# Second relational layer of a graph block: products of rounded parts, gate by tanh, node tiles and first queries at other places

## The diff under test

- The second layer's relations, root and node projection become products of rounded parts in three passes. A panel is rounded into a ring of three buffers, and the subtraction is written over the panel itself. The mix behind the first gate and the relu behind the root write the rounded parts of their results.
- The node projection ahead of a gate covers the first 128 nodes; the rest is laid into the gate, in the mix lane (both gates).
- A quarter of the alpha product, the second half of its outputs from the nodes, is also in the mix lane inside the gate; its sum is added when the rest is drained, and the sigmoid follows.
- The first queries of a gate are rounded, split and moved behind the root, not behind the node projection.
- The gate uses tanh: the query tensor is halved at the start, and each batch's sum gets the sum of its halved queries added.
- Splitting a panel is one subtraction and not six, except where a panel list asks for six pieces. The gelus of the feed-forward network are drained one by one.

```diff
+    pieces = 1
...
-        for c in range(KC):
-            cut = slice(c * COLS, (c + 1) * COLS)
+        n = 6 * COLS // self.pieces
+        for c in range(self.pieces):
+            cut = slice(c * n, (c + 1) * n)
             ins = pool.tensor_tensor(self.low[:, cut], self.load.ap[:, cut], self.high[:, cut], ALU.subtract)
...
+class SplitInPlace(SplitPanel):
+
+    def __init__(self, lane, k, panel, ring):
+        self.load = lane.panel(k.panel[panel])
+        self.high, self.low, self.before = ring.take(self), ring.lows[self.load.which], None
+        self.free = ring.free(self)
+        self.high_ready, self.ready = lane.mark("A"), lane.mark("P")
+
+    @property
+    def used(self):
+        return self.load.freed
+
+    @used.setter
+    def used(self, mark):
+        self.load.freed = mark
+
+    def round(self, act):
+        for user in self.free:
+            act.wait_ge(*(user.used if isinstance(user, SplitInPlace) else user).at)
+        super().round(act)
+
+
+class HighRing:
+
+    def __init__(self, highs, lows, free):
+        self.aps, self.lows, self.users, self.n = highs, lows, list(free), 0
+
+    def take(self, user):
+        return self.aps[self.n % len(self.aps)]
+
+    def free(self, user):
+        i = self.n % len(self.aps)
+        self.n += 1
+        before, self.users[i] = self.users[i], [user]
+        return before
...
+                if self.parts:
+                    mm = three_passes(pe, ps, [part[:, c, t * P:(t + 1) * P] for part in self.x],
+                                      [part[:, c, :] for part in w], start, stop)
+                else:
+                    mm = pe.matmul(ps, self.x[:, c, t * P:(t + 1) * P], w[:, c, :], start=start, stop=stop)
...
+class GateQueries(Stage):
+
+    time = 0.0
+
+    def __init__(self, lane, qg, parts, stacks, arrived, after=()):
+        super().__init__(lane)
+        self.qg, self.after = qg, after
+        self.high, self.low = parts
+        self.high_bytes, self.low_bytes = self.high.bitcast(F32), self.low.bitcast(F32)
+        self.stacks = [s.rearrange("p (h d) -> p h d", h=2).bitcast(F32) for s in stacks]
+        self.arrived = arrived
+        self.rounded, self.split = lane.mark("A"), lane.mark("V")
+
+    def a(self, act):
+        wait_all(act, self.after)
+        act.activation(self.high, self.qg[:, 0, :], ACT.Copy).then_inc(*self.rounded.by)
+        yield 0.0
+
+    def v(self, dve):
+        wait_all(dve, self.after)
+        dve.wait_ge(*self.rounded.at)
+        dve.tensor_tensor(self.low, self.qg[:, 0, :], self.high, ALU.subtract).then_inc(*self.split.by)
+        yield 0.0
+
+    def s(self, sp):
+        wait_all(sp, self.after)
+        sp.wait_ge(*self.split.at)
+        for b in range(2):
+            GateSum.move_queries(sp, self.stacks[b], self.high_bytes, self.low_bytes, b, self.arrived[b][0])
...
+        if i == 0:
+            wait_all(dve, self.nodes_used)
...
-                               tile.ps.rearrange("p (n l) -> p n l", l=LH), ACT.Sigmoid).then_inc(*tile.drained.by)
+                               tile.ps.rearrange("p (n l) -> p n l", l=LH), ACT.Tanh, scale=0.5).then_inc(*tile.drained.by)
...
+    def shift(self, dve, b):
+
+        x = self.out[:, :, b * NB:(b + 1) * NB]
+        dve.wait_ge(*self.summed[b * KC + KC - 1].at)
+        dve.tensor_tensor(x, x, self.query_sums[:, :, b:b + 1].to_broadcast([P, KC, NB]), ALU.add).then_inc(
+            *self.shifted[b].by)
...
+class SplitLow(Stage):
...
+        wait_all(dve, self.after)
+        for c, mark in enumerate(self.ready):
+            dve.wait_ge(*mark.at)
+            ins = dve.tensor_tensor(self.low[:, c, :], self.x[:, c, :], self.high[:, c, :], ALU.subtract)
+        ins.then_inc(*self.done.by)
...
+    def order(self):
+
+        first, late = len(self.ready), range(len(self.ready), KC)
+        if not self.parts:
+            return [(self.late, c) for c in late]
+        return [(self.rounded, c) for c in range(first)] + [(self.late, first)] + [
+            turn for c in late[1:] for turn in ((self.late, c), (self.rounded, c - 1))] + [(self.rounded, KC - 1)]
+
+    def a(self, act):
+        for what, c in self.order():
+            if what is self.late:
+                act.wait_ge(*self.summed[c - len(self.ready)].at)
+                act.activation(self.out[:, c, :], self.out[:, c, :], ACT.Sigmoid,
+                               bias=self.k.col("bq", c)).then_inc(*self.late[c].by)
+            else:
+                act.wait_ge(*self.mixed[c].at)
+                act.activation(self.parts[0][:, c, :], self.out[:, c, :], ACT.Copy).then_inc(*self.rounded[c].by)
+        yield self.time
...
+        def rgcn(hT, panels_at, bias, after, gather_after, parts=None):
+            n = len(gates)
+
+            def relu_parts(eng, i, ps):
+                eng.activation(H1[:, i, :], ps, ACT.Relu, bias=k.col(bias, i))
+                return eng.activation(h1_parts[0][:, i, :], ps, ACT.Relu, bias=k.col(bias, i))
+
+            lin = LinearFeatures(G, k, [(PANELS[panels_at] + 2 * R, hT)], KC,
+                                 relu_parts if parts else act_col(k, H1, ACT.Relu, bias), "A",
+                                 after=after, tail=gathered, tail_after=gather_after, tail_inputs=1,
+                                 parts=parts and parts[2 * R:2 * R + 2])
+            if parts:
+                low = SplitLow(G, H1, *h1_parts, [tile.drained for tiles, _, _ in lin.groups for tile in tiles])
+            arrived = [(sem_, n * GateSum.MOVES * B // 2) for sem_ in rows_arrived]
+            queries = GateQueries(G, QG, query_parts, stacks, arrived, after=[lin.done, qg.done] + after)
+            if parts:
+                node_panels.append(parts[2 * R + 2:])
+                hg = LinearTiles(G, h1_parts, [0], node_panels[n], copy_half(tok(13)), after=[low.done], fetch=False,
+                                 parts=True)
+            else:
+                node_panels.append([G.panel(k.panel[PANELS["hg_w"] + i]) for i in range(2)])
+                hg = LinearTiles(G, H1, [0], node_panels[n], copy_half(tok(13)), after=[lin.done])
+            node_ready[n].update(hg.ready)
             if not gates:
                 query_panels.extend(G.panel(k.panel[PANELS["qg_w"] + i]) for i in range(2))
             gates_at.append(G.time())
             gate = GateSum(G, tok(13), (node_high, node_low), QG, query_parts, QT, banks[7], H3, zs, pairs, stacks,
-                           [(s, len(gates) * GateSum.MOVES * B // 2) for s in rows_arrived],
-                           GATE_UNIT[len(gates)], POOL_NODES[len(gates)], query_ready,
-                           after=[hg.done, lin.done, qg.done, code.done])
+                           arrived, GATE_UNIT[n], POOL_NODES[n], queries, query_ready, node_ready[n], nodes_used[n],
+                           query_sums, after=[query_sum.done, hg.done, lin.done, qg.done, code.done])
             gates.append(gate)
             change = GateTanh(G, u(14), u(12), u(4), after=[gate.done])
-            alpha = LinearFeatures(G, k, [(PANELS["alpha_w"], H1), (PANELS["alpha_w"] + 2, H3)], KC,
+            alpha = LinearFeatures(G, k, [(PANELS["alpha_w"], H1), (PANELS["alpha_w"] + 2, H3)], 3,
                                    act_col(k, H2, ACT.Sigmoid, "bq"), "A", drain_after=[gate.done],
                                    last_after=[gate.done])
-            return GateMix(G, alpha, change, H1, H2)
+            rest = LinearFeatures(G, k, [(PANELS["alpha_w"] + 3, H3)], 3, lambda eng, i, ps: eng.tensor_tensor(
+                H2[:, 3 + i, :], ps, partials[n][:, i, :], ALU.add), "V", drain_after=partial_ready[n])
+            return GateMix(G, k, alpha, rest, change, H1, H2, h2_parts if n == 0 else None)
...
+        def rest_of_nodes(n):
+            rest = LinearTiles(M, h1_parts if n else H1, [1], node_panels[n], copy_half(tok(13)), fetch=False,
+                               parts=bool(n))
+            node_ready[n].update(rest.ready)
+            if n:
+                nodes_used[n].append(rest.turns[-1][2].filled)
+
+        def partial_alpha(n):
+            partial_ready[n].append(LinearFeatures(M, k, [(PANELS["alpha_w"] + 1, H1)], 3, copy(partials[n]), "V").done)
+
+        rest_of_nodes(0)
...
+        partial_alpha(0)
...
+        spare = M.panels[(M.npanel + 2) % len(M.panels)]
+        highs = HighRing([high_places[1], rounded_slots[spare], high_places[0]], rounded_slots,
+                         [[m_turn2.done], [slots.last[spare].freed], [m_turn2.done, first.done]])
+        early_parts = PanelParts(M, k, [PANELS["rel2"] + i for i in range(2)], highs, pieces=KC).parts
+        rel2_parts = early_parts + PanelParts(
+            G, k, [PANELS["rel2"] + i for i in range(2, 2 * R + 2)] + [PANELS["hg_w"] + i for i in range(2)],
+            highs, spacing=6.0).parts
+        for r in range(R):
+            sent2 = LinearTokens(G, k, [(PANELS["rel2"] + 2 * r, h2_parts)], 2, copy_half(messages[r]),
```

(60 more changed lines are left out.)

135 lines of the change are left out of this document (85 added, 50 removed).

## The program it belongs to

```python
def _rgcn(x, W_rel, W_root, bias, src, dst, etype):
    xr = jnp.einsum('ni,rio->rno', x, W_rel)              # three relations
    msg = xr[etype, src]
    out = x @ W_root + bias
    for r in range(NUM_RELATIONS):
        m = etype == r
        s = jax.ops.segment_sum(jnp.where(m[:, None], msg, 0.0), dst, num_segments=n)
        c = jax.ops.segment_sum(m.astype(x.dtype), dst, num_segments=n)
        out = out + s / jnp.maximum(c, 1.0)[:, None]
    return out

def _gate(h, q, Wg, bg, Wq, bq):                          # q: 8 x 64 queries
    hg = jnp.einsum('bnf,gf->bng', h3, Wg[:, :F])         # node projection
    qg = jnp.einsum('blf,gf->blg', q, Wg[:, F:]) + bg
    attn = jax.nn.sigmoid(hg[:, :, None, :] + qg[:, None, :, :])
    qi = jnp.einsum('bnlf,blf->bnf', attn, q)
    alpha = jax.nn.sigmoid(jnp.einsum('bnf,gf->bng', h3, Wq[:, :F])
                           + jnp.einsum('bnf,gf->bng', qi, Wq[:, F:]) + bq)
    hn = alpha * jnp.tanh(qi) + (1.0 - alpha) * h3
    return hn.reshape(B * N, F)

h = jax.nn.relu(_rgcn(x, W_rel1, W_root1, b1, src, dst, edge_type))
h = _gate(h, query_embs, Wg, bg, Wq, bq)
h = jax.nn.relu(_rgcn(h, W_rel2, W_root2, b2, src, dst, edge_type))
h = _gate(h, query_embs, Wg, bg, Wq, bq)
```

## Baseline

| what | us |
|---|---|
| median of three runs | 1690.99 |
| profiled execution, its own time / its span | 1688.3 / 1686.2 |
| TensorE busy (89%) | 1497.9 |
| VectorE / GpSimd / ScalarE busy | 913.4 / 600.1 / 493.8 |

### Profiler output for the unedited kernel

The page is one execution under the profiler, slowest core; times in us unless marked ns, Lnnn a source line. Parts: engine busy times, 40 slices in busy tenths (PEclk is TensorE's granted clock), DMA queues, the critical chain, the costliest instruction groups (busy, mean ns, idle before and its releaser), DMA issues.

```text
span 1686.2 us, 17290 instructions
## 1 busy us (share of the span) xinstructions
PE 1497.9 (89%) x6750; PEld 1095.9 (65%) x6765; DVE 913.4 (54%) x1451; ACT 493.8 (29%) x881; POOL 600.1 (36%) x364
## 2 busy tenths in 40 slices
PE   6999988869998899989999889889999798769897
PEld 3576645547676666779976758555757757536674
DVE  5632869992115789662335641642357755883314
ACT  0004774541007876344400012300212120331113
POOL 0001867880006789469800026200006620000442
PEclk9999996779999999989999599999998899979899
DMA  4334312403324346264223043013424013111400
GB/s 176 141 131 139 104 47 66 129 30 141 140 94 150 116 147 206 75 253 169 86 103 150 0 146 136 10 62 154 168 105 167 29 41 132 70 51 36 192 0 19
DMA packets 30464, 181.74 MB, mean 108 GB/s; under 512 B 4640, under 2 KB 5152, under 8 KB 13736
## 3 DMA queue, kind: packets, MB, share of 16 engines
q1 hardware_dynamic: 30384, 180.64, 29.7%
HBM read 167.25 MB, written 0.79 MB: 100 GB/s over the span
## 4 chain that ended last, share of the span: by engine, by line
PE 57%; issue 22%; DVE 11%; ACT 5%; POOL 5%; DMA 1%; SPq 0%; DVEq 0%; ACTq 0%; POOLq 0%
PE bank L500 18%; PE bank L425 7%; PE bank L341 4%; PE bank L1013 4%; PE bank L343 4%; PE bank L342 4%; DVE arena L1098 2%; PE bank L2676 2%; ACT arena L1050 2%; POOL arena L1080 2%; POOL later_weight_low L295 2%; PE bank L548 2%; PE bank L1852 1%; PE bank L842 1%; PE bank L1649 1%
## 5 line engine op out<-in xcount | busy, mean ns | idle before, releaser
L500 PE MATMUL bank<-panel,arena 128*128 128x384 f32 x1392 | 473.1, 492 | 10.8 <-DVE arena L2196 2.8
L1080 POOL TENSOR_TENSOR arena<-arena 128x1536 f32<-128x1536 f32 (+1 forms) x96 | 322.8, 3387 | 274.1 <-ACT arena L1050 273.8
L500 PEld LDWEIGHTS bank<-panel,arena 128*128 128x128 f32 x1392 | 264.4, 192 | 182.1 <-issue 5.1
L425 PE MATMUL bank<-arena,panel 128*128 128x256 f32 x1116 | 262.6, 385 | 22.4 <-ACT arena L2538 14.1
L425 PEld LDWEIGHTS bank<-arena,panel 128*128 128x128 f32 x1116 | 212.7, 193 | 60.0 <-issue 14.1
L1050 ACT ACTIVATE arena<-bank 128x512 f32<-128x512 f32 x384 | 202.2, 604 | 125.7 <-PE bank L1013 80.3
L1098 DVE TENSOR_REDUCE arena<-arena 128x32 f32<-128x2048 f32 x96 | 219.4, 2286 | 4.3 <-POOL arena L1080 1.1
L649 POOL TENSOR_TENSOR small_g<-small_g,exponents 128x2 f32<-128x2 f32 (+1 forms) x12 | 15.3, 1277 | 527.5 <-DVE small_g L705 527.4
L1013 PE MATMUL bank<-gate_pairs,gate_stack 128*128 128x512 f32 x384 | 164.3, 520 | 33.9 <-ACT arena L1050 30.1
L295 POOL TENSOR_TENSOR later_weight_low<-panel,later_weight_high 128x384 fp32r<-128x384 f32 x108 | 118.6, 1134 | 52.8 <-ACT later_weight_high L289 52.8
L1013 PEld LDWEIGHTS bank<-gate_pairs,gate_stack 128*128 128x128 f32 x384 | 77.6, 206 | 81.7 <-ACT arena L1050 39.3
(11 more groups left out here) (356 smaller groups left out, 2295.3 us busy)
## 6 DMA issues: line engine op xcount, KB each, us to landing
panel<-in_panels SPq DMA_DIRECT2D x128, 1152.0 KB, 6.1
row_pair<-in_rows SPq DMA_DIRECT2D x15, 384.0 KB, 8.8
row<-in_rows SPq DMA_DIRECT2D x12, 384.0 KB, 6.3
gate_stack<-node_high SPq DMA_DIRECT2D x16, 192.0 KB, 2.8
gate_stack<-node_low SPq DMA_DIRECT2D x16, 192.0 KB, 3.1
gate_stack<-query_high SPq DMA_DIRECT2D x32, 96.0 KB, 2.2
gate_stack<-query_low SPq DMA_DIRECT2D x32, 96.0 KB, 2.2
arena<-in_x SPq DMA_DIRECT2D x2, 768.0 KB, 5.5
```

The source lines that it names most:

```text
L425: mm = pe.matmul(ps, w[:, c, o * P:(o + 1) * P], x[:, c, :], start=start, stop=stop)
L500: mm = pe.matmul(ps, x[:, c, t * P:(t + 1) * P], w[:, c, :], start=start, stop=stop)
L1080: pool.tensor_tensor(z, z, q, ALU.mult).then_inc(*self.multiplied[i].by)
```

## Forecast, written ahead of the run

TensorE was taken to set the time around the change, except in the first gate, bound by handovers between engines. Savings of 42 us outside the gates and 3 inside gave 1691 - 45 = 1646 us, 8 times in 10 between 1624 and 1668.

## On the chip

Change in run time: -0.76%.

The kernel after takes 1678.8 us (median of ten runs, 1672.5 to 1683.8) against 1691.3 us of before (ten runs): ratio 0.9924, 95% interval 0.9904 to 0.9943. That is 12.5 us less where 45 were forecast, and outside the range. The profiled execution spans 1677.5 us against 1686.2.

The account below looks back on a forecast made before the run.

Parts of the forecast that it names:

- net forecast for both gates: Inside both gates: fewer table loads against products moved into idle TensorE time, a net gain of 3 us.
- a quarter out, longer drain: Behind each gate: the alpha quarter moved saves 7.8 us, less 1.3 for the longer drain; 13 for both.
- moved products fit into idle time: Inside the gates: 15.6 us of products into the first, about 14 into the second, into TensorE's idle 40 and 18 us.
- the drain behind alpha gets 1.3 us longer: Behind each gate's alpha: the longer drain takes 1.3 us off the 7.8 us saved by moving a quarter.
- three passes save 9.5 us net between the gates: Relations 46.7 to about 37.5 us, root about 3 less, 2 to 3 us given back as waits.
- tanh removes most of the table loads: In the gates: tanh should share a table with exp and gelu; most of 33 loads of 1.28 us go.
- its 42 us outside: Outside the gates: shorter passes, half node projections, alpha quarters and earlier queries together save 42 us.
- Ahead of the first gate: Before the first gate: half the node projection leaves, 7.9 of 15.75 us; queries moved up save about 2 us.
- The rival with the slow end: Between the gates: panels split without overlap add some 50 us, time 1697 us; no own chance given, slower overall 0.02.

## Review

### Why the prediction was wrong

The measured gain of 12.5 us is the gain of tanh with the gelus drained one by one, and the rest of the change comes to nothing in the sum: these two put alone into the kernel before gave 1678.3 us, and the whole change 1678.8. The forecast was 1646. Its terms against the two traces:

| term | forecast | measured |
|---|---|---|
| up to the first gate: half the node projection out, queries earlier | -9.9 | -5.5 |
| first gate (half of the net forecast for both gates) | -1.5 | -4.7 |
| first alpha: a quarter out, longer drain | -6.5 | +8.3 (-4.5 and 12.8 of idle time) |
| relations to the second gate | -19.0 | -12.7 |
| second gate and alpha | -8.0 | +2.5 (-1.4 and 3.9 of idle time) |
| join and all behind it | 0 | +3.5 |
| sum | -45 | -8.7 between the traces |

Two steps carry most of the 36 us that are missing: the longer drains behind both alphas (forecast 2.6 us, measured 16.7) and the moved products (11 us less gained in the two rows with alpha, though tanh gave more there than was forecast).

**That moved products fit into idle time.** The forecast laid 15.6 and 14 us of products into 40 and 18 us of idle TensorE time and counted every microsecond taken out elsewhere as gained. That a stage has idle time did not mean that it could take them in. The kernel before, by first gate and second gate with its alpha:

```profile
157.00:381.00 224.00, 184.30 (x582) 117.16 (x582) 185.75 (x171) 135.49 (x242) 169.39 (x49) 0.84 0.28 88
508.50:723.40 214.90, 198.21 (x786) 148.71 (x786) 167.14 (x131) 138.07 (x242) 154.07 (x48) 0.99 0.42 139
```

With the whole change but sigmoid kept (1706.2 us), TensorE is busy 194.9 and 209.0 us there, 10.6 and 10.8 more, and the two stretches are 10.7 and 13.7 us longer, although 40 and 17 us of idle time were in them. With tanh it depends on the gate. In the first, against tanh alone, TensorE is busy 8.0 us more (180.2 to 188.3) and the gate is 1.2 us shorter; by an estimate from these traces some 3 us more of its products came out behind it (19.2 us to alpha's end, where 24.1 less the quarter of 7.8 would be 16.3). In the second, tanh had already used the idle time up: of 17 us before, 7 were left with tanh alone, and 8.6 us more of work (199.0 to 207.6) made it 8.0 longer. So the forecast gave the same idle microseconds to tanh and to the products. A likely reason why the idle time took nothing in with sigmoid is that TensorE takes its instructions in order and waits there for other engines' handovers, so that a product delays the gate's next unit unless it lies exactly where the engine waits; no run tried other places for the products.

With the node tile and the queries moved on top of tanh, 9.6 us went from between the gates, the second gate became 9.3 us longer, and behind the first gate 7.4 us of spilled work appeared. The time went from 1678.3 to 1681.9 us, which the noise doesn't tell apart. The quarter of alpha paid behind the first gate, 12.3 us less to alpha's end for 3.8 of idle time, and nothing around the second (214.7 to 214.4 us, and 3.9 of idle time more), where TensorE was 97% busy; in all it was worth 6.9 us (1681.9 to 1675.0).

**That the drain behind alpha gets 1.3 us longer.** It got 12.8 us longer behind the first gate and 3.9 behind the second. During the mix behind it GpSimd subtracts the first two panels of the relations. With these subtractions taken out of the mix (one left out, one put behind it) the gap fell from 14.3 to 8.2 us and the time from 1678.8 to 1671.0. While they run, a VectorE operation of the mix takes 1.1 to 1.2 us instead of 0.42. This agrees with what the Trainium skill states in "SBUF — State Buffer", "Who interferes with whom": a VectorE instruction with two SBUF inputs contends with a GpSimd instruction that reads SBUF, and the order of issue decides which of the two blocks. Another 3.8 us have to do with queue order: VectorE drains the sums of alpha's second half ahead of all six mixes, where before ScalarE drained while VectorE mixed; with the second layer's products back in f32, and so no subtractions at all there, the gap is 5.3 us where it was 1.5, and putting three mixes ahead of the drains took 2.4 of 3.9 us back behind the second gate. The last 3 us, from 5.3 to 8.2, go with the six subtractions that make the rounded parts of the result; no run took those alone away.

**That three passes save 9.5 us net between the gates.** The passes themselves came as forecast, 0.17 us each at the full clock, and the subtraction of a panel (5.1 us in one piece) kept up. Yet against f32 products the stretch shrank by 4.7 us. Two losses can be read from the trace, and were not tried apart: about 2 us at the halved clock behind the 14 us gap (with f32 products and a gap of 5.3 us some 1.5 us are lost in the same way, so little of this is the parts' own), and this wait in the root, which the f32 kernel doesn't have; timelines of ScalarE and TensorE of the kernel after:

```profile
463.83 2.12 ACT L289 ACTIVATE relation_high<-panel 128x2304 fp32r<-128x2304 f32 x1 [12.03 <-DMA panel<-in_panels]
465.86 0.46 ACT L2866 ACTIVATE arena<-bank,cols 128x256 f32<-128x256 f32 x1
```

```profile
460.54 2.75 PE L2856 MATMUL bank<-arena 128*128 128x256 f32 x12
466.73 0.58 PE L379 MATMUL bank<-hidden_high,rounded_panel 128*128 128x256 f32 x1 [3.44 <-ACT hidden_high L2867]
```

ScalarE sits for 12.03 us on the load of the last panel, ahead of the relus in its queue; the banks aren't drained, and TensorE idles for 3.44 us (its first product behind that waits for the relu). With the gap counted, the parts cost 9.0 us to save 4.7; with f32 put back the kernel took 1675.0 us, in an interval that overlaps that of 1678.8.

**That tanh removes most of the table loads.** Right, and worth more than was allowed for it. Where the kernel before has 33 loads around the two gates, five are left, and the traces have 1283 ns for each. The Trainium skill has the same figure in "ScalarE activation tables: per-element evaluation and per-set limits", "What a function is on this engine". In the kernel before, tanh and the single gelu drains were worth 13 us (1691.7 to 1678.3 us in that comparison); in the kernel after, putting both back cost 27.4 us. The difference lies in the gates: with sigmoid the moved products lengthen them by 24 us in all, with tanh by 7, and so the rest of the change without tanh would have made the kernel 15 us slower than before (1706.2 us). So the forecast's net of 3 us for the gates stood for two large terms of opposite sign, and its 42 us outside were partly the same microseconds. In the second gate 16.2 us of TensorE's idle time before were waits for gelus that stood behind a table load in batches of three; the loads and the batches went together, and no run has one without the other.

**Ahead of the first gate** half the node projection went, but the wait for the stacks showed instead: TensorE, which had 6.6 us of the mix lane's products to do while they were loaded, now idles 5.35 us. The forecast counted the removal and not the filler.

The rival with the slow end, panels split one behind another for 50 us more, did not come: the preparation overlapped, but for the waits told above.

### What to carry to other kernels

Moving work into another stage's idle time is a gain only where the engine waits at that very place in its queue and nothing else in the change has used that time up; price it as added to the receiving stage, and take off only what a row shows as a wait there. When a handover from one engine to another gets new work around it, ask what the third engine does in that moment: operations of VectorE on two SBUF operands behind GpSimd's subtractions took nearly three times as long. And when a change has several parts, build each alone: here one of them alone gave as much as the whole, and the others decided how much that one was worth.

### What the runs showed of the hardware that was not expected

- A VectorE operation of 0.42 us with both operands in SBUF lengthened to 1.1-1.2 us, about the length of one GpSimd piece (1.05 to 1.14 us), beside six pieces in a row; GpSimd lost only 0.5 to 1 us per six. In the gates, where a GpSimd instruction takes 3.4 us, VectorE's split of the queries took 3.90 and 4.17 us, and 0.95 us in the same kernel at 532.9 us, with GpSimd idle. In both cases the price was about one GpSimd instruction.
- After 14.3 us without a product TensorE's clock was granted at 0.55 over the next 5 us, after 8.2 us at 0.64, after 5.3 us at 0.69 and after 1.5 us at 1.00. The length of the gap alone doesn't set it: behind 14.8 us, in the kernel with three mixes ahead of the drains, it was 0.61, and behind 14.3 us, in the kernel with sigmoid back, 0.50.
- Table loads can cost time on an engine that is busy only about 60% of a stage: 32 more loads (37 and not 5), 41 us of ScalarE's time, and the gelus in batches of three were worth 27.4 us of the kernel's.
